# A gated delta-rule layer: the mix product as two half-height array tiles, its matrix in two halves, and a shared PSUM bank

## The chip, the cores and the metric

The kernel runs on one core of one Trainium2 chip. The metric is the device time of one execution in microseconds (us). TensorE (PE) multiplies, VectorE (DVE) and ScalarE (ACT) work on its results in PSUM, GpSimd (POOL) works on SBUF alone, SyncE (SP) issues most transfers. The engines run side by side, each through its own list of instructions, and wait for each other by counting semaphores. PSUM has eight banks of 512 fp32 values per partition. In the profile's words PE is the matmul itself and PEld the load of its weights, a separate instruction that can run ahead of the matmul before it.

## The reference

128 sequences of 32 tokens and 256 channels pass a layer with two residual parts. What matters here is the first:

```
x' = weights[conditions] applied to x               # one 32x32 matrix per sequence
qkv = x' W_qkv ; z = x' W_z                          # 16 q/k heads, 32 v heads, 128 wide
conv = silu(causal convolution of qkv, 4 taps)
q, k = l2norm(q), l2norm(k) ; beta = sigmoid(.) ; decay = exp(-exp(A) softplus(.))
state = state * decay ; delta = (v - k state) * beta
state = state + k (x) delta ; o = q state            # for 32 steps in a row
y = o * silu(z) ; y = y * rsqrt(mean(y^2) + 1e-6) * norm_w
out = y W_out ; x = x + out
x = x + ffn(lora(x))                                 # the second part
```

All arithmetic is fp32 or split into a high and a low part that together carry fp32.

## The kernel before

The recurrence of one sequence and one head is a 32x32 lower triangular matrix ("mix") from the values v to the outputs o. GpSimd solves for these matrices, and TensorE applies them: o = v mix. Four sequences of 32 tokens make a *quad* of 128 tokens, and their four 32x32 blocks lie on the diagonal of a 128x128 matrix, with zeros elsewhere (`mixbuf`, zeroed once). One chunk is four quads, 512 tokens.

After a first stage the work runs in 16 *periods*, one for each q/k head, and a period in 16 *slots* (`slot(j)` in every engine's program): 8 chunks times 2 value heads. Periods 0 to 12 and the first half of 13 also compute q and k for a head three periods ahead, half a head's chunk per slot; the last 40 slots don't. In slot s, the order written by hand is:

- TensorE: `v_proj` of slot s+1 into bank psA (six matmuls of 512 columns), `qk_half` into psS (six), `turn_v` (four 128x128 transposes of the convolved v into psT), `z_proj` into psB (six), in every second slot `prods_of` (products of q and k in tiles of 32 array columns), `sums_of` (sums of y squared of slot s-1, also in tiles of 32 columns), `apply_mix` (four fp32 products of 128x128 into psO, two passes of the array each), and `out_proj` of slot s-1 into psW (twelve of 256 columns).
- ScalarE: `silu_half`, `y_parts` of s-1 (high part and square of y, both read from PSUM), `tap_v`, `tap_half`, `v_to_tokens` (SiLU of the turned v from psT into `vtok`), `gate` (SiLU of z from psB), `mean_square`, `rows_out`.
- VectorE: `add_out` of s-2, `y_rest` of s-1, `conv_v` (three taps of the convolution of v, each on the result of the one before), `conv_half` (three taps for q or k), `gate_y` (o times the gate, in place in psO).
- GpSimd: the small root `rstd_of` for each slot, and between them the solve for the next period.
- SyncE: `load_mix_parts` brings a period's mix blocks from DRAM into `mixbuf`, 28 quads once the period before has nearly done with them, the last 4 after it.

`apply_mix` of slot s waits for `vtok` of s and for `y_low`, that is for the last reader of psO in slot s-1.

Of the kernel before, what the change touches and what calls it, by code (L numbers as in the profile page):

```python
# [36 lines left out]
def build_program(nc, x, itok_set, itok_ad, cond_w, w_qk, w_vz, w_o, w_ab, gate_col, norm_w,  # L37
                  lora_w, lora_a, lora_b, scal_col, ad_col, w1, w3, w2, had, ident_in, out):
    with ExitStack() as ctx:
# [19 lines left out]
        mixf = mixbuf[:, :].bitcast(F32)  # L59
        mixT = mixf.rearrange("p (v q t) -> p v q t", v=NV, q=NQUAD)  # L60
        prods = solve[:, 0:T * RW].rearrange("p (i c) -> p i c", c=RW)
# [41 lines left out]
        def bank(name, n=1):  # L103
            return ctx.enter_context(nc.psum_tensor(name, [P, 512 * n], F32))
        psA, psB, psT, psO, psR, psS = (bank(n) for n in ("psA", "psB", "psT", "psO", "psR", "psS"))
        psW = bank("psW", 2)
        psRv = psR[:, 0:QC * RW].rearrange("p (q c) -> p q c", c=RW)
        ps_sums = psR[:, QC * RW:QC * RW + QC]
        psQ = psS
        yT = psO[:, :]  # L110
        psWv = psW[:, :].rearrange("p (q o) -> p q o", o=HID)
# [26 lines left out]
            "o_mm", "y_ready", "y_sq", "out_mm", "ms_ready", "rstd_ready", "acc_done"))  # L138
        sum_mm, ld_mix_end, wo_split, taps_set = map(sem, ("sum_mm", "ld_mix_end", "wo_split", "taps_set"))
        ld_ffn, had_mm, had_ev, had_add, w2_ready, w_high, w_low, lora_high, lora_low, msk = map(sem, (  # L140
# [114 lines left out]
        def _(sp):  # L255
# [51 lines left out]

            def load_mix(kk, q0, q1, loaded):
                src = mix_d[kk].rearrange("(q b) v s t -> b v s q t", b=QB)
                for b in range(QB):  # L310
                    for v in range(NV):
                        sp.dma_start(mixT[32 * b:32 * b + 32, v, q0:q1, 32 * b:32 * b + 32],
                                     src[b, v, :, q0:q1]).then_inc(loaded, 16)

            def load_mix_parts(kk):

                sp.wait_ge(st_mix, (kk + 1) * 16)
                if kk:
                    sp.wait_ge(o_mm, kk * NU + 1 - NV)
                load_mix(kk, 0, NQUAD - QC, ld_mix)  # L320
                if kk:
                    sp.wait_ge(o_mm, kk * NU + 1)
                load_mix(kk, NQUAD - QC, NQUAD, ld_mix_end)

# [27 lines left out]
            sp.wait_ge(zero_mix, 1)  # L352
            load_mix_parts(0)
            products(NCH)
            load_prods(1)
            load_betas(1)
            for i in range(NKH - 1):
                load_vz(i + 1)
                if i + 2 < NKH:
                    sp.wait_ge(diff_ready, i + 2)  # L360
                    load_decays(i + 2)
                if i + 4 < NKH:
                    load_qk(i + 4)
                store_mix(i + 1)
                if i + 2 < NKH:
# [3 lines left out]
                load_mix_parts(i + 1)  # L369

# [305 lines left out]
        def _(pe):  # L676
# [113 lines left out]

            def apply_mix(u, v, c):
# [17 lines left out]
            def period(i, n_qk, n_before):  # L809
# [3 lines left out]
                def slot(j):  # L813
                    s, c, v = i * NU + j, j // 2, j % 2
                    if j < NU - 1:
                        if j == 0:
                            pe.wait_ge(wvz_ready, i * 4 + 3)
                        v_proj(s + 1, 1 - v, (j + 1) // 2 * CH)
                    elif not last:
                        pe.wait_ge(wvz_ready, i * 4 + 5)  # L820
                        v_proj(s + 1, 0, 0)
                    if c < n_qk:
# [3 lines left out]
                    turn_v(s, v)  # L826
                    if j < NV:
                        pe.wait_ge(wvz_ready, i * 4 + (2, 4)[j])
                    z_proj(s, v, c * CH)
                    done = half_of(i, j, n_qk, n_before)  # L830
                    if done and done[1] == 1:
                        pe.wait_ge(ms_ready, s - 1 if not first or j else 0)
                        prods_of(done[0], 0)
                    before = half_of(i, j - 1, n_qk, n_before) if j else None
                    if before and before[1] == 1:
                        pe.wait_ge(rows_ev, before[0] + 2)
                    if not (first and j == 0):
                        sums_of(s - 1)
                    if j == 0:
                        pe.wait_ge(ld_mix, (i + 1) * (16 * QB * NV))  # L840
                    if j == NU - NV:
                        pe.wait_ge(ld_mix_end, (i + 1) * (16 * QB * NV))
                    apply_mix(s, v, c * CH)
# [105 lines left out]
        def _(act):  # L949
# [134 lines left out]
            def gate(u):  # L1084
                act.wait_ge(z_mm, u + 1)
                act.wait_ge(y_ready, u + 1)
                act.activation(gateT[:, :], psB[:, :], ACT.Silu).then_inc(z_ready, 1)  # L1087

            def y_parts(u, par):
                act.wait_ge(y_ready, u + 1 + 1)  # L1090
                act.wait_ge(out_mm, u)
                act.activation(y_hi[par], yT, ACT.Copy).then_inc(y_high, 1)  # L1092
                act.wait_ge(sum_mm, u)
                act.activation(ysq[:, :], yT, ACT.Square).then_inc(y_sq, 1)

# [41 lines left out]
            def period(i, n_qk, n_before):  # L1137
# [3 lines left out]
                def slot(j):  # L1141
# [8 lines left out]
                    if not (last and j == NU - 1):  # L1150
                        tap_v(s + 1, 1 - v)
                    if done and done[1] == 0:
                        square_q(done[0], 0)
# [4 lines left out]
                    if j == 2 and not first:  # L1158
                        wo_high(i, 1)
                    v_to_tokens(s)  # L1160
                    gate(s)
# [84 lines left out]
        def _(dve):  # L1246
# [35 lines left out]
            def conv_qk(w, par):  # L1282
                banks, bufs = qk_banks[par], qk_conv[par]
                for n in range(3):
                    for a in range(2):
                        if n == 0:
                            dve.wait_ge((q_tap, k_tap)[a], w + 1)
                        else:
                            dve.wait_ge(qk_chain, w * 4 + (2 * n - 1 + a))
                        tap(bufs[a], banks[a], taps_qk[:, a, :], n + 1).then_inc(  # L1290
                            qk_chain if n < 2 else (q_conv, k_conv)[a], 1)

            def conv_v(u, v):
                dve.wait_ge(v_tap, u + 1)
                for j in (1, 2, 3):
                    if j > 1:
                        dve.wait_ge(v_chain, u * 2 + j)
                    ins = tap(conv[:, v, :], psA, taps_v[:, v, :], j)
                    ins.then_inc(v_chain if j < 3 else v_conv, 1)

            def gate_y(u):
                dve.wait_ge(o_mm, u + 1 + 1)
                dve.wait_ge(z_ready, u + 1 + 1)
                dve.wait_ge(y_low, u + 1)
                dve.tensor_tensor(yT, psO[:, :], gateT[:, :], ALU.mult).then_inc(y_ready, 1)  # L1305

# [8 lines left out]
            def y_rest(u, par):  # L1315
                dve.wait_ge(y_sq, u + 1)
                dve.tensor_tensor(y_lo[par], yT, y_hi[par].bitcast(F32), ALU.subtract).then_inc(y_low, 1)

# [10 lines left out]

            def conv_half_of(w, a):  # L1330
                dve.wait_ge((q_tap, k_tap)[a], w + 1)
                for n in range(3):
                    if n:
                        dve.wait_ge(qk_chain, w * 4 + (2 * a + n))
                    tap(conv_half[:, :], psQ, taps_qk[:, a, :], n + 1).then_inc(
                        qk_chain if n < 2 else (q_conv, k_conv)[a], 1)

# [20 lines left out]
            def period(i, n_qk, n_before):  # L1358
# [3 lines left out]
                def slot(j):  # L1362
# [3 lines left out]
                    if not (first and j == 0):  # L1366
                        y_rest(s - 1, 1 - v)
                    if not (last and j == NU - 1):
                        conv_v(s + 1, 1 - v)
                    if j in (1, 2) and not first:  # L1370
                        wo_rest_half(i, j - 1)
                    if c < n_qk:
                        conv_half_of(i * NCH + (EARLY + c), v)
                    gate_y(s)
# [171 lines left out]
```

## Time and profile before

| | us |
|---|---|
| median of 3 runs (2566.56 to 2570.66) | 2570.2 |
| the profiled execution | 2569.33 |
| its span | 2567.5 |
| TensorE busy | 2417.3 (94%) |
| VectorE busy | 1951.5 (76%) |
| GpSimd busy | 1829.6 (71%) |
| ScalarE busy | 1418.5 (55%) |

The span is what the profiler saw between the first and the last instruction; 1.8 us of the execution lie outside. The periods run from about 228 us to about 2210 us, and the second part of the layer follows.

### The profile page before, as it was taken

How to read it: one execution, taken by the hardware profiler on the slowest of the kernel's cores; microseconds unless marked ns; L12 is line 12 of the kernel's file. 1: busy time of each engine (PE TensorE's matmuls, PEld its weight loads, DVE VectorE, ACT ScalarE, POOL GpSimd, SP SyncE). 2: the span in 40 equal slices, each digit the busy share in tenths (PEclk: the TensorE clock that was granted, in tenths of full speed). 3: DMA queues.
4: the chain of work that ended last, by engine and by line, in shares of the span. 5: the costliest groups of instructions: out<-in, count | busy, mean ns of one | idle time of the engine just before them, and what ended most of it. 6: DMA issues, size and time to landing. Idle time of an engine off the chain costs nothing.

```text
span 2567.5 us, 71463 instructions
## 1 busy us (share of the span) xinstructions
PE 2417.3 (94%) x29120; PEld 2060.6 (80%) x29120; DVE 1951.5 (76%) x3293; ACT 1418.5 (55%) x2774; POOL 1829.6 (71%) x1831
## 2 busy tenths in 40 slices
PE   5574999999999999999999999999999989899998
PEld 4463888888888888888888888888887778788887
DVE  3676888888888888888888888888886778632221
ACT  2763566666666666666666666666664444323231
POOL 2287979797979797979797979797979872432222
PEclk9787999999999999999999999999999999999999
DMA  3232020303030303030303030302021111000000
GB/s 114 67 101 66 14 73 15 73 15 73 15 73 15 73 16 73 14 73 14 73 14 73 14 73 14 73 21 67 24 59 43 27 34 61 1 9 16 8 16 17
DMA packets 244637, 110.12 MB, mean 43 GB/s; under 512 B 220080, under 2 KB 233136, under 8 KB 239792
## 3 DMA queue, kind: packets, MB, share of 16 engines
q1 hardware_dynamic: 176608, 88.31, 13.3%
q10 hardware_dynamic: 67584, 17.05, 2.9%
q8 instruction: 217, 3.56, 0.6%
q14 instruction: 84, 0.69, 0.1%
q0 software_dynamic: 144, 0.52, 0.1%
HBM read 65.74 MB, written 40.11 MB: 41 GB/s over the span
## 4 chain that ended last, share of the span: by engine, by line
PE 69%; POOL 11%; issue 11%; ACT 4%; DVE 4%; DMA 1%; SPq 0%; POOLq 0%; ACTq 0%; DVEq 0%
PE psW L806 12%; PE psA L684 12%; PE psB L684 12%; PE psS L684 11%; PE psO L796 9%; PE psT L777 4%; POOL solve L233 3%; POOL step_tmp L231 3%; POOL mixbuf L663 3%; PE psR L787 3%; PE psR L725 2%; DVE conv L1280 1%; PE psR L731 1%; PE psW L880 1%; POOL rstd L577 1%
## 5 line engine op out<-in xcount | busy, mean ns | idle before, releaser
L1311 DVE SCALAR_TENSOR_TENSOR acc<-psW,rstd,acc 128x256 f32<-128x256 f32 x1024 | 424.5, 477 | 184.2 <-POOL rstd L577 106.6
L1280 DVE SCALAR_TENSOR_TENSOR conv<-psA,taps_v,conv 128x496 f32<-128x496 f32 (+2 forms) x768 | 548.7, 714 | 19.2 <-ACT conv L1063 1.2
L1280 DVE SCALAR_TENSOR_TENSOR conv_half<-psS,taps_qk,conv_half 128x496 f32<-128x496 f32 (+2 forms) x648 | 463.0, 715 | 15.2
L233 POOL TENSOR_TENSOR solve<-solve,step_tmp 128x62 f32<-128x62 f32 (+17 forms) x496 | 441.9, 891 | 38.9
L577 POOL TENSOR_TENSOR rstd<-ms,half 128x4 f32<-128x4 f32 x256 | 258.0, 1008 | 264.6 <-ACT ms L1098 264.5
L231 POOL TENSOR_TENSOR step_tmp<-solve 128x62 f32<-128x62 f32 (+17 forms) x496 | 408.8, 824 | 29.4
L806 PE MATMUL psW<-wo_hi,y_halves 128*128 128x256 f32 x2048 | 401.8, 294 | 4.2 <-DVE acc L1311 1.9
L796 PE MATMUL psO<-mixbuf,vtok 128*128 128x128 f32 x2048 | 298.1, 289 | 52.1 <-DMA mixbuf<-mix_d 33.7
L806 PEld LDWEIGHTS psW<-wo_hi,y_halves 128*128 128x128 f32 x2048 | 318.1, 192 | 7.6 <-DVE wo_lo L1327 5.6
L796 PEld LDWEIGHTS psO<-mixbuf,vtok 128*128 128x128 f32 x2048 | 249.6, 192 | 58.1 <-DMA mixbuf<-mix_d 34.1
L806 PE MATMUL psW<-wo_lo,y_halves 128*128 128x256 f32 x1024 | 290.9, 284 | 0.0
L1077 ACT ACTIVATE qkT<-conv_half 128x512 f32<-128x512 f32 x216 | 136.0, 630 | 252.1 <-DVE conv_half L1280 252.1
L1063 ACT ACTIVATE conv<-psA,taps_v 128x512 f32<-128x512 f32 x256 | 176.0, 687 | 150.8 <-PE psA L684 149.9
L663 POOL TENSOR_TENSOR mixbuf<-conv,mixbuf 128x512 fp32r<-128x512 f32 x64 | 85.7, 1338 | 237.1 <-ACT mixbuf L1228 237.1
L1087 ACT ACTIVATE gateT<-psB 128x512 f32<-128x512 f32 x256 | 152.5, 596 | 146.1 <-PE psB L684 146.1
L684 PE MATMUL psB<-xhi,wvz_hi 128*128 128x512 f32 x512 | 223.9, 437 | 0.0
L684 PE MATMUL psA<-xhi,wvz_hi 128*128 128x512 f32 x512 | 204.1, 399 | 0.7 <-DVE conv L1280 0.7
L684 PE MATMUL psA<-xlo,wvz_hi 128*128 128x512 f32 x512 | 203.9, 398 | 0.0
L684 PE MATMUL psA<-xhi,wvz_lo 128*128 128x512 f32 x512 | 203.4, 397 | 0.0
L1092 ACT ACTIVATE y_halves<-psO 128x512 fp32r<-128x512 f32 x256 | 151.9, 593 | 92.2 <-DVE psO L1305 90.2
L684 PE MATMUL psB<-xlo,wvz_hi 128*128 128x512 f32 x512 | 202.3, 395 | 0.0
L1305 DVE TENSOR_TENSOR psO<-psO,gateT 128x512 f32<-128x512 f32 x256 | 177.4, 693 | 32.1 <-PE psO L796 31.8
(258 smaller groups left out, 5619.4 us busy)
## 6 DMA issues: line engine op xcount, KB each, us to landing
prods_d<-rows ACTq DMA_DIRECT2D x128, 130.0 KB, 3.0
solve<-prods_d SPq DMA_DIRECT2D x16, 1040.0 KB, 7.4
mix_d<-solve SPq DMA_DIRECT2D x16, 1024.0 KB, 4.8
mixbuf<-mix_d SPq DMA_DIRECT2D x128, 112.0 KB, 3.5
wvz_in<-in_w_vz SPq DMA_DIRECT2D x16, 516.0 KB, 5.2
wqk_in<-in_w_qk SPq DMA_DIRECT2D x16, 260.0 KB, 2.7
solve<-in_x SPq DMA_DIRECT2D x8, 512.0 KB, 4.0
wo_in<-in_w_o SPq DMA_DIRECT2D x16, 256.0 KB, 5.4
```

The costliest lines, as they stand in the source:

```text
L231: return (lambda: eng.tensor_tensor(tmp, dec[:, vs, 0:r, r].unsqueeze(3).broadcast_to([P, heads, r, n]), mix[:, vs, r, r:T].unsqueeze(2).b ...
L233: lambda: eng.tensor_tensor(rows_, rows_, tmp, ALU.subtract))
L577: pool.tensor_tensor(rstd[:, par, :], ms[:, par, :], half[:, 0:QC], ALU.pow).then_inc(rstd_ready, 1)
L663: pool.tensor_tensor(hidh[1][:, m, :], hidf[:, m % 2, :], hidh[0][:, m, :].bitcast(F32), ALU.subtract).then_inc(hid_low, 1)
L684: mm = pe.matmul(ps, w[:, k0 + k, :], m[:, k, cols], start=(n == 0), stop=(n == 3 * KH - 1))
L796: mm = pe.matmul(psO[:, q * P:(q + 1) * P], vtok[:, q * P:(q + 1) * P], mixf[:, m0:m0 + P], start=True, stop=True)
L806: mm = pe.matmul(psWv[:, q, :], y[:, cols], w[:, v, :], start=(n == 0), stop=(n == 2))
L1063: act.activation(conv[:, v, :], psA[:, :], ACT.Copy, scale=taps_v[:, v, TAPS - 1:TAPS]).then_inc(v_tap, 1)
L1087: act.activation(gateT[:, :], psB[:, :], ACT.Silu).then_inc(z_ready, 1)
L1280: return dve.scalar_tensor_tensor(d, s, w[:, TAPS - 1 - j:TAPS - j], d, ALU.mult, ALU.add)
L1305: dve.tensor_tensor(yT, psO[:, :], gateT[:, :], ALU.mult).then_inc(y_ready, 1)
L1311: last = dve.scalar_tensor_tensor(acc[:, quad + q, :], psWv[:, q, :], rstd[:, par, q:q + 1], acc[:, quad + q, :], ALU.mult, ALU.add)
```

## The change

The mix product of a quad becomes two products, one for each half of its 128 tokens. Each uses 64 rows of the array (the tokens of two sequences), 128 columns of weights (`vtok`, as before) and 64 columns of moving data. The two halves write to two different banks: psO and psB are now one tensor `psOB` of two banks, and each bank holds 256 of the 512 columns of o. The mix matrix needs only 64 columns per quad, so one period's fill half of `mixbuf`, and even and odd periods have a half each; its load is one piece, and waits only for the period two before. As psB is taken, z goes into psT, after the turned v has been read from there; `z_proj` moves behind `sums_of`, `turn_v` ahead of `qk_half`, and ScalarE's `v_to_tokens` ahead of `square_q` and `tap_half`. VectorE's six taps alternate: v, v, q/k, v, q/k, q/k. What reads o takes it from two banks in runs of 64.

```
@@ buffers
-        mixT = mixf.rearrange("p (v q t) -> p v q t", v=NV, q=NQUAD)
+        HP = P // 2
+        mixT = mixf.rearrange("p (k v q t) -> p k v q t", k=2, v=NV, q=NQUAD)
-        psA, psB, psT, psO, psR, psS = (bank(n) for n in ("psA", "psB", "psT", "psO", "psR", "psS"))
+        psA, psT, psR, psS = (bank(n) for n in ("psA", "psT", "psR", "psS"))
+        psOB = bank("psOB", 2)
+        psO, psB = psOB[:, 0:CH], psOB[:, CH:2 * CH]
+        psZ = psT
+        o_rows = psOB[:, :].rearrange("p (r c) -> p r c", r=2)[:, :, 0:CH // 2]
+        yT = o_rows.rearrange("p r (q t) -> p q r t", t=HP)
@@ SyncE
+            def load_mix(kk):
+                sp.wait_ge(st_mix, (kk + 1) * 16)
+                if kk > 1:
+                    sp.wait_ge(o_mm, (kk - 1) * NU + 1)
...
+                        t0 = b * T % HP
+                        sp.dma_start(mixT[32 * b:32 * b + 32, kk % 2, v, :, t0:t0 + T], src[b, v]).then_inc(ld_mix, 16)
@@ TensorE
             def z_proj(u, v, c):
-                pe.wait_ge(z_ready, u + 1)
-                three(psB[:, :], wvz_hi, wvz_lo, 4 * v + 2, bass.ds(c, CH)).then_inc(z_mm, 1)
+                pe.wait_ge(v_tok, u + 1 + 1)
+                three(psZ[:, :], wvz_hi, wvz_lo, 4 * v + 2, bass.ds(c, CH)).then_inc(z_mm, 1)
             def turn_v(u, v):
                 pe.wait_ge(v_conv, u + 1 + 1)
-                pe.wait_ge(v_tok, u + 1)
+                pe.wait_ge(z_ready, u + 1)
@@ apply_mix
                 for q in range(QC):
-                    m0 = v * (NQUAD * P) + c + q * P
-                    mm = pe.matmul(psO[:, q * P:(q + 1) * P], vtok[:, q * P:(q + 1) * P],
-                                   mixf[:, m0:m0 + P], start=True, stop=True)
+                    for r in range(2):
+                        ps = slice(r * HP, (r + 1) * HP)
+                        mm = pe.matmul(o_rows[:, r, q * HP:(q + 1) * HP], vtok[ps, q * P:(q + 1) * P],
+                                       mixT[ps, k, v, quad + q, :], start=True, stop=True)
@@ VectorE
+                    v_tap_of(*v_args, 1)
+                    v_tap_of(*v_args, 2)
+                    half_tap_of(*half_args, 0)
+                    v_tap_of(*v_args, 3)
+                    half_tap_of(*half_args, 1)
+                    half_tap_of(*half_args, 2)
```

On TensorE, one slot of period 0 without products of q and k, before (psT takes the turned v, psB takes z, psR the sums, psO the mix product, psW the output projection; a number behind x counts equal rows):

```order
L684 MATMUL psS<-xlo,wqk_hi 128x512
L777 MATMUL psT<-ident,conv 128x128 [waits v_tok,v_conv]
L777 MATMUL psT<-ident,conv 128x128 x3
L684 MATMUL psB<-xhi,wvz_hi 128x512 [waits z_ready,wvz_ready]
...
L684 MATMUL psB<-xlo,wvz_hi 128x512
L787 MATMUL psR<-ones,ysq 32x1 [waits ms_ready,y_sq]
L787 MATMUL psR<-ones,ysq 32x1 x15
L796 MATMUL psO<-mixbuf,vtok 128x128 [waits y_low,v_tok]
L796 MATMUL psO<-mixbuf,vtok 128x128 x3
L806 MATMUL psW<-wo_hi,y_halves 128x256 [waits y_low,acc_done,wo_ready]
```

The same slot on TensorE now:

```order
L780 MATMUL psT<-ident,conv 128x128 [waits z_ready,v_conv]
L780 MATMUL psT<-ident,conv 128x128 x3
...
L687 MATMUL psS<-xlo,wqk_hi 128x512
L790 MATMUL psR<-ones,ysq 32x1 [waits ms_ready,y_sq]
L790 MATMUL psR<-ones,ysq 32x1 x15
L687 MATMUL psT<-xhi,wvz_hi 128x512 [waits v_tok,wvz_ready]
...
L687 MATMUL psT<-xlo,wvz_hi 128x512
L801 MATMUL psOB<-mixbuf,vtok 128x64 [waits y_low,v_tok]
L801 MATMUL psOB<-mixbuf,vtok 128x64 x7
L811 MATMUL psW<-wo_hi,y_halves 128x256 [waits y_low,acc_done,wo_ready]
```

The z projection now stands between the sums and the mix product and waits for `v_tok`, the turned v's last reader; the mix product is eight matmuls of 64 columns in place of four of 128.

On VectorE, the taps of one slot in period 0, before (conv is v's buffer, conv_half that of q or k):

```order
L1280 SCALAR_TENSOR_TENSOR conv<-psA,taps_v,conv 128x16x31 [waits v_tap]
L1280 SCALAR_TENSOR_TENSOR conv<-psA,taps_v,conv 128x16x30 [waits v_chain]
L1280 SCALAR_TENSOR_TENSOR conv<-psA,taps_v,conv 128x16x29 [waits v_chain]
L1280 SCALAR_TENSOR_TENSOR conv_half<-psS,taps_qk,conv_half 128x16x31 [waits q_tap]
L1280 SCALAR_TENSOR_TENSOR conv_half<-psS,taps_qk,conv_half 128x16x30 [waits qk_chain]
L1280 SCALAR_TENSOR_TENSOR conv_half<-psS,taps_qk,conv_half 128x16x29 [waits qk_chain]
L1305 TENSOR_TENSOR psO<-psO,gateT 128x512 [waits y_low,z_ready,o_mm]
```

And the same place on VectorE now:

```order
L1283 SCALAR_TENSOR_TENSOR conv<-psA,taps_v,conv 128x16x31 [waits v_tap]
L1283 SCALAR_TENSOR_TENSOR conv<-psA,taps_v,conv 128x16x30 [waits v_chain]
L1283 SCALAR_TENSOR_TENSOR conv_half<-psS,taps_qk,conv_half 128x16x31 [waits q_tap]
L1283 SCALAR_TENSOR_TENSOR conv<-psA,taps_v,conv 128x16x29 [waits v_chain]
L1283 SCALAR_TENSOR_TENSOR conv_half<-psS,taps_qk,conv_half 128x16x30 [waits qk_chain]
L1283 SCALAR_TENSOR_TENSOR conv_half<-psS,taps_qk,conv_half 128x16x29 [waits qk_chain]
L1312 TENSOR_TENSOR psOB<-psOB,gateT 128x4x2x64 [waits y_low,z_ready,o_mm]
```

The first tap of q or k has moved ahead of the last tap of v; the gate's product has the same elements in another pattern.

## Rows read from the trace of the kernel before

**Rows 1.** Windows of three stretches (us, busy us per engine, count, granted clock, DMA share):

```profile
360.00:1945.00 1585.00, 1583.94 (x21215) 1353.59 (x21214) 1408.81 (x2424) 1012.73 (x2013) 1337.61 (x1350) 1.00 0.18 43
1945.00:2106.00 161.00, 142.69 (x1494) 121.72 (x1493) 110.87 (x204) 71.69 (x150) 143.30 (x150) 0.95 0.13 35
2106.00:2206.00 100.00, 99.19 (x1126) 84.54 (x1125) 81.89 (x149) 49.14 (x102) 34.15 (x31) 1.00 0.15 46
```

**Rows 2.** The same windows, for the mix product's line L796 alone (PE, PEld):

```profile
360.00:1945.00 1585.00, 231.77 (x1600) 193.71 (x1600) 1.00 0.18 43
1945.00:2106.00 161.00, 26.09 (x176) 22.12 (x176) 0.95 0.13 35
2106.00:2206.00 100.00, 18.64 (x129) 15.62 (x130) 1.00 0.15 46
```

**Rows 3.** Timeline of TensorE's matmuls in one slot (start us, length us, count):

```profile
1013.15 0.60 PE L777 MATMUL psT<-ident,conv 128*128 128x128 f32 x4
1013.50 0.48 PE L684 MATMUL psB<-xhi,wvz_hi 128*128 128x512 f32 x1
...
1014.52 0.40 PE L684 MATMUL psB<-xhi,wvz_lo 128*128 128x512 f32 x1
1014.75 0.40 PE L684 MATMUL psB<-xlo,wvz_hi 128*128 128x512 f32 x1
1015.08 0.43 PE L787 MATMUL psR<-ones,ysq 128*32 128x1 f32 x32
1015.44 1.16 PE L796 MATMUL psO<-mixbuf,vtok 128*128 128x128 f32 x8
1016.36 0.48 PE L806 MATMUL psW<-wo_hi,y_halves 128*128 128x256 f32 x2
```

**Rows 4.** Timeline of the weight loads in the same slot:

```profile
1013.15 0.36 PEld L777 LDWEIGHTS psT<-ident,conv 128*128 128x128 f32 x3
1013.47 0.19 PEld L684 LDWEIGHTS psB<-xhi,wvz_hi 128*128 128x128 f32 x1
...
1015.08 0.35 PEld L787 LDWEIGHTS psR<-ones,ysq 128*32 128x32 f32 x32 [0.37 <-issue]
1015.44 0.97 PEld L796 LDWEIGHTS psO<-mixbuf,vtok 128*128 128x128 f32 x8
1016.33 0.30 PEld L806 LDWEIGHTS psW<-wo_hi,y_halves 128*128 128x128 f32 x2
```

**Rows 5.** Weight loads by line, 360 to 1900 us (busy, mean ns | idle before, releaser):

```profile
L787 PEld LDWEIGHTS psR<-ones,ysq 128*32 128x32 f32 x6208 | 70.3, 112 | 35.8 <-issue 35.7
L725 PEld LDWEIGHTS psR<-qkT 128*32 128x32 f32 x3104 | 47.8, 110 | 35.2 <-issue 35.2
```

**Rows 6.** Timeline of TensorE, products of q and k in another slot:

```profile
1006.37 0.65 PE L725 MATMUL psR<-qkT 128*32 128x64 f32 x32
1006.84 0.45 PE L731 MATMUL psR<-ones,sqq 128*32 128x1 f32 x32
```

**Rows 7.** VectorE's taps of v by line, 360 to 1900 us:

```profile
L1280 DVE SCALAR_TENSOR_TENSOR conv<-psA,taps_v,conv 128x496 f32<-128x496 f32 (+2 forms) x582 | 415.8, 714 | 13.7
```

**Rows 8.** Timeline of TensorE in one of the last 16 slots:

```profile
2161.92 0.60 PE L777 MATMUL psT<-ident,conv 128*128 128x128 f32 x4
```

**Rows 9.** Timeline of ScalarE there:

```profile
2162.12 0.69 ACT L1063 ACTIVATE conv<-psA,taps_v 128x512 f32<-128x512 f32 x1 [0.99 <-PE psA L684]
2162.70 0.59 ACT L1082 ACTIVATE vtok<-psT 128x512 f32<-128x512 f32 x1
```

**Rows 10.** TensorE's waits, 1945 to 2206 us (us in total, times, longest):

```profile
PE psO L796 <- DVE y_halves L1317: 17.2, 16, 2.1
```

**Rows 11.** The page: the mix product's group, and the mix matrix's transfers:

```profile
L796 PE MATMUL psO<-mixbuf,vtok 128*128 128x128 f32 x2048 | 298.1, 289 | 52.1 <-DMA mixbuf<-mix_d 33.7
mixbuf<-mix_d SPq DMA_DIRECT2D x128, 112.0 KB, 3.5
```

More of the change, by code:

```diff
@@ L109, in build_program, with as_y @@
         psQ = psS
-        yT = psO[:, :]
+        psZ = psT
+        o_rows = psOB[:, :].rearrange("p (r c) -> p r c", r=2)[:, :, 0:CH // 2]
+        yT = o_rows.rearrange("p r (q t) -> p q r t", t=HP)
+        def as_y(a):
+            return a.rearrange("p (q r t) -> p q r t", r=2, t=HP)
         psWv = psW[:, :].rearrange("p (q o) -> p q o", o=HID)
@@ L138, in build_program @@
             "o_mm", "y_ready", "y_sq", "out_mm", "ms_ready", "rstd_ready", "acc_done"))
-        sum_mm, ld_mix_end, wo_split, taps_set = map(sem, ("sum_mm", "ld_mix_end", "wo_split", "taps_set"))
+        sum_mm, wo_split, taps_set = map(sem, ("sum_mm", "wo_split", "taps_set"))
         ld_ffn, had_mm, had_ev, had_add, w2_ready, w_high, w_low, lora_high, lora_low, msk = map(sem, (
@@ L306, in store_mix @@
                              solve[:, X0:X0 + NV * T * T]).then_inc(st_mix, 16)
-            def load_mix(kk, q0, q1, loaded):
+            def load_mix(kk):
+                sp.wait_ge(st_mix, (kk + 1) * 16)
+                if kk > 1:
+                    sp.wait_ge(o_mm, (kk - 1) * NU + 1)
                 src = mix_d[kk].rearrange("(q b) v s t -> b v s q t", b=QB)
@@ L311, in load_mix @@
                     for v in range(NV):
[L312 to L323, printed above, removed]
+                        t0 = b * T % HP
+                        sp.dma_start(mixT[32 * b:32 * b + 32, kk % 2, v, :, t0:t0 + T], src[b, v]).then_inc(ld_mix, 16)
             def load_qk(n):
@@ L352, in _ @@
             sp.wait_ge(zero_mix, 1)
-            load_mix_parts(0)
+            load_mix(0)
             products(NCH)
@@ L368, in _ @@
                     load_betas(i + 2)
-                load_mix_parts(i + 1)
+                load_mix(i + 1)
             sp.wait_ge(wqk_ready, 2 * NKH)
@@ L789, in sums_of, with apply_mix @@
                 mm.then_inc(sum_mm, 1)
-            def apply_mix(u, v, c):
+            def apply_mix(u, k, v, quad):
                 pe.wait_ge(v_tok, u + 1 + 1)
@@ L821, in slot @@
                         v_proj(s + 1, 0, 0)
+                    turn_v(s, v)
                     if c < n_qk:
@@ L825, in slot @@
                         qk_half(i * NCH + (EARLY + c), v, (c + AHEAD) % NCH * CH)
[L826 to L829, printed above, removed]
                     done = half_of(i, j, n_qk, n_before)
@@ L838, in slot @@
                         sums_of(s - 1)
+                    if j < NV:
+                        pe.wait_ge(wvz_ready, i * 4 + (2, 4)[j])
+                    z_proj(s, v, c * CH)
                     if j == 0:
                         pe.wait_ge(ld_mix, (i + 1) * (16 * QB * NV))
-                    if j == NU - NV:
-                        pe.wait_ge(ld_mix_end, (i + 1) * (16 * QB * NV))
-                    apply_mix(s, v, c * CH)
+                    apply_mix(s, i % 2, v, c * QC)
                     if not (first and j == 0):
@@ L1086, in gate @@
                 act.wait_ge(y_ready, u + 1)
-                act.activation(gateT[:, :], psB[:, :], ACT.Silu).then_inc(z_ready, 1)
+                act.activation(gateT[:, :], psZ[:, :], ACT.Silu).then_inc(z_ready, 1)
             def y_parts(u, par):
@@ L1091, in y_parts @@
                 act.wait_ge(out_mm, u)
-                act.activation(y_hi[par], yT, ACT.Copy).then_inc(y_high, 1)
+                act.activation(as_y(y_hi[par]), yT, ACT.Copy).then_inc(y_high, 1)
                 act.wait_ge(sum_mm, u)
-                act.activation(ysq[:, :], yT, ACT.Square).then_inc(y_sq, 1)
+                act.activation(as_y(ysq[:, :]), yT, ACT.Square).then_inc(y_sq, 1)
             def mean_square(u, par):
@@ L1151, in slot @@
                         tap_v(s + 1, 1 - v)
+                    v_to_tokens(s)
                     if done and done[1] == 0:
@@ L1159, in slot @@
                         wo_high(i, 1)
-                    v_to_tokens(s)
                     gate(s)
@@ L1291, in conv_qk, with v_tap_of @@
                             qk_chain if n < 2 else (q_conv, k_conv)[a], 1)
+            def v_tap_of(u, v, j):
+                if j == 1:
+                    dve.wait_ge(v_tap, u + 1)
+                else:
+                    dve.wait_ge(v_chain, u * 2 + j)
+                tap(conv[:, v, :], psA, taps_v[:, v, :], j).then_inc(v_chain if j < 3 else v_conv, 1)
             def conv_v(u, v):
-                dve.wait_ge(v_tap, u + 1)
                 for j in (1, 2, 3):
[L1296 to L1299, printed above, removed]
+                    v_tap_of(u, v, j)
             def gate_y(u):
@@ L1304, in gate_y @@
                 dve.wait_ge(y_low, u + 1)
-                dve.tensor_tensor(yT, psO[:, :], gateT[:, :], ALU.mult).then_inc(y_ready, 1)
+                dve.tensor_tensor(yT, yT, as_y(gateT[:, :]), ALU.mult).then_inc(y_ready, 1)
             def add_out(u, par, quad):
@@ L1316, in y_rest @@
                 dve.wait_ge(y_sq, u + 1)
-                dve.tensor_tensor(y_lo[par], yT, y_hi[par].bitcast(F32), ALU.subtract).then_inc(y_low, 1)
+                dve.tensor_tensor(as_y(y_lo[par]), yT, as_y(y_hi[par].bitcast(F32)), ALU.subtract).then_inc(y_low, 1)
             def wo_rest():
@@ L1328, in wo_rest_half, with half_tap_of, convs @@
                                          wo_hi[:, v, :].bitcast(F32), ALU.mult, ALU.subtract).then_inc(wo_ready, 1)
[L1330 to L1336, printed above, removed]
+            def half_tap_of(w, a, n):
+                if n == 0:
+                    dve.wait_ge((q_tap, k_tap)[a], w + 1)
+                else:
+                    dve.wait_ge(qk_chain, w * 4 + (2 * a + n))
+                tap(conv_half[:, :], psQ, taps_qk[:, a, :], n + 1).then_inc(
+                    qk_chain if n < 2 else (q_conv, k_conv)[a], 1)
+            def convs(v_args, half_args):
+                if half_args is None:
+                    if v_args is not None:
+                        conv_v(*v_args)
+                elif v_args is None:
+                    for n in range(3):
+                        half_tap_of(*half_args, n)
+                else:
+                    v_tap_of(*v_args, 1)
[4 more added lines that the diff above has]
+                    half_tap_of(*half_args, 2)
             def help_solve(kk):
@@ L1367, in slot @@
                         y_rest(s - 1, 1 - v)
-                    if not (last and j == NU - 1):
-                        conv_v(s + 1, 1 - v)
                     if j in (1, 2) and not first:
                         wo_rest_half(i, j - 1)
-                    if c < n_qk:
-                        conv_half_of(i * NCH + (EARLY + c), v)
+                    convs(None if last and j == NU - 1 else (s + 1, 1 - v),
+                          (i * NCH + (EARLY + c), v) if c < n_qk else None)
                     gate_y(s)
```

## The prediction

> **What bounds the kernel now.** I read first the busy times in windows, which divide the span into stretches with different limits. From 360 to 1945 us TensorE is busy 1583.94 of 1585 us at a granted clock of 1.00, the 2.4 GHz level, while VectorE is busy 1408.81 us [rows 1]. The mix product's line has 1600 passes there, eight to a slot [rows 2], so 200 slots of 7.93 us, in which TensorE has no idle time and VectorE 0.88 us. In this stretch TensorE's own list is the time. The 22 slots after it (176 passes) take 7.3 us each although they no longer project q and k: TensorE is busy 142.7 of 161 us, and 17.2 us of the rest are the mix product waiting for VectorE's `y_rest` [rows 1, 2, 10]. The last 16 (129 passes in 100 us) are TensorE's again, 6.2 us each [rows 1, 2].
>
> Then I read one slot on TensorE in order of time, beside its weight loads, because a busy matmul row does not say whether streaming or loading sets its pace. Three things are to be seen. First, four transposes stream 128 columns in one pass, yet three loads take 0.32 us to the next one's start, 0.107 us each; the mix product streams two passes per load, and its eight loads go from 1015.44 to 1016.33, 0.111 us each [rows 4]. With half the streaming the pace was the same: a load of 128 columns takes about 0.107 us, and the mix product stands at that floor already. Second, when the array goes from full tiles to tiles of 32 columns the loader stands still for 0.37 us [rows 4]; over a stretch this costs 35.7 us in one half of the slots and 35.2 us in the other, where the products of q and k come first [rows 5]. For the matmuls it is less: z's pitch is 0.23 us (1014.52 to 1014.75), so the next could start at 1014.98, and the first load of the sums begins at 1015.08 [rows 3, 4]: 0.10 us. Third, behind such a switch the first load is not hidden: the mix product's first load starts at 1015.44, right after the sums' loads end at 1015.43, and its matmuls can only follow it. From the mix product to the output projection nothing is lost: that load starts at 1016.33, under the last pass [rows 4].
>
> **The change part by part.**
>
> *The mix product itself.* It had 8 loads of 128 columns with 128 columns of moving data each; it gets 16 loads of 128 columns, on 64 rows each, with 64 columns of moving data. No row shows a half-height tile. If the two halves work side by side, the block is 8 pairs at the loader's 0.107 to 0.111 us: what it took before. Only the last pass is shorter, by what a pass of 64 columns saves: in the products of q and k, 32 passes of 64 columns in four tiles go from 1006.37 to 1006.84, 0.059 us for a group of four [rows 6], against 0.111, so 0.05 us. If the halves load one after the other, 8 loads more: +0.86 us. If a half-height load takes half as long, the pair falls to the 0.059 us of [rows 6]: 8 x 0.052 = -0.42 us. I take the middle, -0.05, because the transposes show the load as the floor and their row is the nearest: the weights have 128 columns in both.
>
> The Trainium skill says on this, in "TensorE: Matmul & The Clock Gate", section "LDWEIGHTS (loading the stationary operand)", that a load's time goes with its columns and that 32 rows load no faster than 128; the page's figure for the 128 columns agrees with the 0.107 us of [rows 4]. The same skill's "TensorEngine Tiling (Array Packing)", section "Theoretical Speedup", promises up to twofold for a contraction of at most 64; that would be the third rival below. No row here has a half-height tile, so none decides between them.
>
> *The switches.* Before, a slot has two: full to narrow ahead of the sums (or of the products of q and k), narrow to full ahead of the mix product. After, it has four: full to narrow behind `qk_half`, narrow to full ahead of z, full to half-height, and half-height to full ahead of the output projection. The two new ones cost 0.10 us of standing still each if they behave as full to narrow does [rows 3, 4], or nothing if a half-height tile needs no switch. Of first loads that are not hidden there was one, the mix product's; there will be three, z's, the mix product's and the output projection's: 2 x 0.107 more. Sum per slot: 0.20 + 0.21 - 0.05 = +0.36 us.
>
> "TensorEngine Tiling (Array Packing)", section "Key Properties" in the Trainium skill, has a rule that speaks against the change: a change of tiling mode drains the array. For narrow tiles the trace agrees (0.37 us of loader idle). By the rule the half-height tile pays as well, which is the forecast; without it the first rival holds.
>
> *z in the turned v's bank.* z now waits for `v_to_tokens` of its own slot; behind z the mix product, the output projection and the next v projection are queued. Where q and k are still projected, those six matmuls (6 x 0.23 = 1.4 us) and the sums lie between the transposes and z. In the last 40 slots only the sums do. There the transposes start at 2161.92 and take 4 x 0.107; with 0.10 for the switch and 0.36 for the sums (1015.08 to 1015.44) z could load at 2162.81, but ScalarE copies v from 2162.70 for 0.59 us, to 2163.29 [rows 3, 8, 9]. With the wake-up z is about 0.6 us late in each. With q and k it has 1.4 - 0.5 = 0.9 us to spare, which covers ScalarE's usual lateness.
>
> *VectorE, ScalarE, GpSimd.* The alternation takes away at most the pauses between dependent taps, 13.7 us on v's in 1540 us [rows 7] and as much again on those of q and k: 0.14 us per slot of an engine that has 0.88 idle. Alternating lets v's last tap end 0.71 us later (one tap, [rows 7]), and its reader comes in the next slot. Reading o in runs of 64 from two banks is shown in no row; five instructions per slot do it, and up to 0.7 us of VectorE's idle time hides a loss, nothing gains by it. `mean_square` moves behind a later gate by some 0.5 us, and what it feeds, `add_out`, also waits for the output projection behind the mix product. All of this at zero while TensorE sets the pace.
>
> *The mix matrix's load.* One piece in place of two. TensorE waits for it once, 33.7 us in the first period [rows 11], which is the first solve's. The piece is 128 KB in place of 112, so by size the 3.5 us to landing become 4.0: +0.5 us once.
>
> *The sum.* Slots with q and k are 13 x 16 + 8 = 216; all but the first pay: 215 x 0.36 = 77 us. The last 16 slots pay 0.36 + 0.6: 15 us. The 24 between would pay 23, but TensorE idles 161 - 142.7 = 18.3 us there, so 5. With the load, 98 us. The profiled execution took 2569.33, within 1 us of the median of 2570.2; 2569 + 98 = 2667 us.
>
> **The rivals.**
>
> 1. *A half-height tile needs no switch.* Then z's first exposed load replaces the mix product's, the mix product is 0.05 shorter, and 215 slots give -11 us; z's lateness in the last 16 slots gives +10 and in the others up to +5. About 2573, no change. For it: nothing in the trace compares heights. Against: the only change of tile in the trace costs time in every slot. A mixture (halved loads but full switches, -0.42 + 0.36 + the end) lands near here too, at 2575.
> 2. *The two halves load one after the other*, so the change doesn't do what it says. +0.36 + 0.86 per slot over 256 slots is +312: about 2880. Against: the sums' 32 loads of 32 columns take 0.35 us, 0.011 each [rows 4], while by columns one takes 0.107 / 4 = 0.027: loads of different tiles do run side by side, at least for columns.
> 3. *Faster.* The half-height load is short, or hides under the other half's product, and no switch is paid. -0.42 - 0.05 per slot takes TensorE to 7.46 us; VectorE needs 1408.81 / 200 + 0.14 = 7.18, so TensorE still sets the pace: 215 x -0.47 = -101, and +3 at the end where z's lateness eats it: 2471. It decides as soon as a pair costs under about 0.06 us and the switches under 0.15 us together; with one of the two new switches paid, 0.21 of the 0.47 is gone, and it is 2515. Against: [rows 4], where half the streaming bought nothing.
>
> **How the numbers follow.** The forecast has 0.50 and its own range is 2635 to 2705 (0.25 to 0.50 us per slot). Rival 1 has 0.19, of which a third falls within 0.2%, a third on each side; 0.2% is about 5 us, what a measurement of this kernel tells from no change. Rival 2 has 0.12, rival 3 0.16 with times from 2471 to 2550, and 0.03 is left for what I have not thought of, slower most likely. Faster: 0.16 + 0.06 = 0.22; same 0.07; slower 0.71. The range leaves out rival 2 and the lower half of rival 3: 2500 to 2715.
>
> **What would show it.** In the changed profile the mix product's weight loads should come in pairs at 0.11 us a pair with about 0.3 us of loader idle ahead of the mix product and of the output projection; pitches of 0.06 or of 0.11 for each single load mean rivals 3 or 2, and a load of the mix product under z's last matmul means rival 1. TensorE's windows should show about 8.3 us a slot in the long stretch, and in the last 16 slots z should wait for `vtok`, some 7.0 us a slot. The forecast is wrong as a whole if TensorE's windows are not longer per slot at the same granted clock.

## The result, and the profile after

The changed kernel takes 2675.3 us (median of 4 runs, 2675.08 to 2677.47) against 2569.0 for the kernel before (4 runs; the table above has the first 3): a ratio of 1.0418, with a 95% interval of 1.0405 to 1.0432. It is slower by 106 us; 2667 us was predicted.

On the page of the changed kernel stand the busy times and the mix product's groups (total us and mean ns, then the idle time before the group and what ended most of it):

```profile
PE 2505.6 (94%) x31168; PEld 2060.9 (77%) x31168; DVE 1932.0 (72%) x3293; ACT 1406.7 (53%) x2774; POOL 1833.4 (69%) x1831
...
L801 PEld LDWEIGHTS psOB<-mixbuf,vtok 64*128 64x128 f32 x4096 | 249.6, 188 | 134.6 <-issue 99.1
L801 PE MATMUL psOB<-mixbuf,vtok 64*128 64x64 f32 x4096 | 284.7, 279 | 40.6 <-DMA mixbuf<-mix_d 35.0
```

TensorE's share is 94%, as it was before, so the share says nothing of what made the kernel slower. The loader's group does: it stood still for 99.1 us ahead of the mix product with the releaser "issue", that is, with nothing in the profile that it waited for.

The windows of all engines (columns as in [rows 1]; the last two follow the same 22 and 16 slots to where they lie now):

```profile
360.00:1945.00 1585.00, 1574.51 (x21676) 1288.00 (x21676) 1323.95 (x2310) 950.61 (x1914) 1274.40 (x1287) 1.00 0.16 41
2036.00:2202.00 166.00, 148.00 (x1676) 120.59 (x1677) 111.83 (x204) 72.39 (x151) 141.77 (x148) 0.98 0.13 35
2202.00:2312.00 110.00, 102.50 (x1210) 83.92 (x1209) 79.00 (x144) 47.32 (x98) 33.86 (x31) 1.00 0.13 41
```

The same windows for the mix product's line alone, which now has 16 passes to a slot:

```profile
360.00:1945.00 1585.00, 210.65 (x3040) 184.40 (x3040) 1.00 0.16 41
2036.00:2202.00 166.00, 24.41 (x352) 21.66 (x352) 0.98 0.13 35
2202.00:2312.00 110.00, 17.74 (x256) 15.52 (x256) 1.00 0.13 41
```

In the long stretch 3040 / 16 = 190 slots stand where 200 stood [rows 2]: 8.34 us a slot in place of 7.93, at the same granted clock of 1.00, with TensorE busy for 1574.51 of 1585 us. (The count of slots in a window is good to about half a slot, 0.02 us per slot.) The 22 slots take 7.55 us each in place of 7.3, the last 16 take 6.9 in place of 6.2. VectorE, ScalarE and GpSimd have the same work in a longer time, so none of them has become the bound.

Counted from start to start of the mix product, and so without the windows' edges (slots counted from 0): slots 1 and 215 are 1695.2 us apart before (238.5 to 1933.7) and 1782.3 now (241.3 to 2023.6), 87.1 more or 0.41 a slot. From slot 215 to 239, at 2108.2 before and 2202.7 now, it is 4.6 more. From there to the last, at 2205.9 and 2313.2, it is 12.8 more, 0.80 a slot.

TensorE's weight loads in one slot with products of q and k (start us, length us; in brackets idle time before, and what ended it), to be laid beside [rows 4]:

```profile
1064.63 0.38 PEld L790 LDWEIGHTS psR<-ones,ysq 128*32 128x32 f32 x32
1065.03 0.19 PEld L687 LDWEIGHTS psT<-xhi,wvz_hi 128*128 128x128 f32 x1
...
1066.62 0.97 PEld L801 LDWEIGHTS psOB<-mixbuf,vtok 64*128 64x128 f32 x16 [0.36 <-issue]
1067.66 0.30 PEld L811 LDWEIGHTS psW<-wo_hi,y_halves 128*128 128x128 f32 x2
```

and its matmuls in the same slot:

```profile
1065.03 0.50 PE L687 MATMUL psT<-xhi,wvz_hi 128*128 128x512 f32 x1
1065.37 0.40 PE L687 MATMUL psT<-xhi,wvz_lo 128*128 128x512 f32 x1
1065.60 0.39 PE L687 MATMUL psT<-xlo,wvz_hi 128*128 128x512 f32 x1
...
1066.30 0.40 PE L687 MATMUL psT<-xlo,wvz_hi 128*128 128x512 f32 x1
1066.63 1.11 PE L801 MATMUL psOB<-mixbuf,vtok 64*128 64x64 f32 x16
1067.66 0.51 PE L811 MATMUL psW<-wo_hi,y_halves 128*128 128x256 f32 x2
```

Three things cost time. z's first load is bare, behind the sums: its first two matmuls are 0.34 us apart, the next two 0.23. From z's last matmul to the mix product's first load are 0.32 us where the pitch is 0.23. And from the mix product's first load to the output projection's are 1.04 us, where it was 0.89 [rows 4]. That is 0.11 + 0.09 + 0.15 = 0.35 us in each slot of the long stretch.

### The profile page after: what moved, and what is told of

Its sections match the earlier page's. It is cut to its first block, busy times and chain, and to the rows that moved or that the text cites. A ratio compares the mean times of both kernels' runs of the same rounds, so it can differ in the third digit from the quotient of the medians.

```text
span 2673.4 us, 75430 instructions
## 1 busy us (share of the span) xinstructions
PE 2505.6 (94%) x31168; PEld 2060.9 (77%) x31168; DVE 1932.0 (72%) x3293; ACT 1406.7 (53%) x2774; POOL 1833.4 (69%) x1831
## 4 chain that ended last, share of the span: by engine, by line
PE 68%; issue 11%; POOL 10%; ACT 6%; DVE 3%; DMA 1%; SPq 0%; POOLq 0%; ACTq 0%; DVEq 0%
PE psT L687 14%; PE psW L811 13%; PE psA L687 11%; PE psS L687 10%; PE psOB L801 8%; PE psT L780 3%; POOL solve L242 3%; POOL step_tmp L240 3%; POOL mixbuf L666 3%; PE psR L790 2%; PE psR L728 2%; DVE conv L1283 1%; PE psR L734 1%; ACT vtok L1085 1%; PE psW L883 1%
## 5 line engine op out<-in xcount | busy, mean ns | idle before, releaser
L1283 DVE SCALAR_TENSOR_TENSOR conv<-psA,taps_v,conv 128x496 f32<-128x496 f32 (+2 forms) x768 | 546.6, 712 | 11.5 <-ACT conv L1066 1.0
L1090 ACT ACTIVATE gateT<-psT 128x512 f32<-128x512 f32 x256 | 152.9, 597 | 395.6 <-PE psT L687 395.6
L801 PEld LDWEIGHTS psOB<-mixbuf,vtok 64*128 64x128 f32 x4096 | 249.6, 188 | 134.6 <-issue 99.1
L801 PE MATMUL psOB<-mixbuf,vtok 64*128 64x64 f32 x4096 | 284.7, 279 | 40.6 <-DMA mixbuf<-mix_d 35.0
L687 PE MATMUL psT<-xhi,wvz_hi 128*128 128x512 f32 x512 | 229.6, 448 | 30.4 <-ACT vtok L1085 30.4
L1312 DVE TENSOR_TENSOR psOB<-psOB,gateT 128x512 f32<-128x512 f32 x256 | 177.6, 694 | 69.3 <-PE psOB L801 69.3
L687 PE MATMUL psT<-xhi,wvz_lo 128*128 128x512 f32 x512 | 202.7, 396 | 0.0
L687 PE MATMUL psT<-xlo,wvz_hi 128*128 128x512 f32 x512 | 202.3, 395 | 0.0
```

What stands on the lines that cost most here:

```text
L687: mm = pe.matmul(ps, w[:, k0 + k, :], m[:, k, cols], start=(n == 0), stop=(n == 3 * KH - 1))
L801: mm = pe.matmul(o_rows[:, r, q * HP:(q + 1) * HP], vtok[ps, q * P:(q + 1) * P], mixT[ps, k, v, quad + q, :], start=True, stop=True)
L1090: act.activation(gateT[:, :], psZ[:, :], ACT.Silu).then_inc(z_ready, 1)
L1283: return dve.scalar_tensor_tensor(d, s, w[:, TAPS - 1 - j:TAPS - j], d, ALU.mult, ALU.add)
L1312: dve.tensor_tensor(yT, yT, as_y(gateT[:, :]), ALU.mult).then_inc(y_ready, 1)
```

## The experiments

**The order and the shared bank, without the tiles.** This kernel has the changed order on TensorE, ScalarE and VectorE and z in the turned v's bank, but the old mix product and mix matrix. As a short diff against the changed kernel:

```
-                    for r in range(2):
-                        ps = slice(r * HP, (r + 1) * HP)
-                        mm = pe.matmul(o_rows[:, r, q * HP:(q + 1) * HP], vtok[ps, q * P:(q + 1) * P],
-                                       mixT[ps, k, v, quad + q, :], start=True, stop=True)
+                    mm = pe.matmul(psO[:, q * P:(q + 1) * P], vtok[:, q * P:(q + 1) * P],
+                                   mixf[:, m0:m0 + P], start=True, stop=True)
```

> The kernel before with everything of the change but the half-height tiles: z in the turned v's bank, z behind the sums, the order on ScalarE, the alternating taps; the mix product stays four full products in one bank, its matrix as before. Theory S (the two new array switches and the loads behind them are the cost): the long stretch keeps its 7.93 us per slot, since z's first load is now bare in place of the mix product's; z's wait for the copied v costs about 0.5 us in the last 40 slots and 0.7 us once a period, together some 15 to 25 us: 2585 to 2595. Rival R (the shared bank and the new order are the cost, the tiles are free): 2640 to 2675.

2602.5 us, a ratio of 1.0135 [1.0118, 1.0152] to the kernel before: +32 us. So the half-height tiles proper, with the bank pair and the mix matrix in halves, cost the other 73. The long stretch with its mix product alone, and TensorE's waits in it (total us, times, longest):

```profile
360.00:1945.00 1585.00, 208.45 (x1584) 207.30 (x1584) 1.00 0.17 43
```

```profile
PE psT L685 <- ACT vtok L1083: 11.2, 26, 0.6
PE psR L726 <- ACT qkT L1078: 4.4, 13, 0.4
PE psA L685 <- DVE conv L1281: 2.3, 13, 0.2
```

1584 / 8 = 198 slots of 8.00 us. From slot 1 to slot 215 it is 1716.7 us by the starts (240.9 to 1957.6), 21.5 more than before. In the kernel before, this window shows no wait of TensorE; the three new ones make 17.9 us, most of the 21.5. Over the whole run z's wait for the copied v is 30.2 us. That this comes close to the whole loss of 32 is chance: in the last 40 slots z's wait partly stands in for the wait for `y_halves`, which falls from 17.2 to 11.5 us. The loss is above the expected range, which had nothing for the two smaller waits.

**z ahead of the products and sums again, with the tiles kept.** Against the changed kernel, in the slot:

```
+                    if j < NV:
+                        pe.wait_ge(wvz_ready, i * 4 + (2, 4)[j])
+                    z_proj(s, v, c * CH)
                     done = half_of(i, j, n_qk, n_before)
...
-                    z_proj(s, v, c * CH)
```

> The changed kernel with z_proj put back ahead of the sums, so that the narrow sums go straight over to the half-height mix product: three switches of the array per slot in place of four, and z's first load hidden under the matmuls before it. Theory S: 0.10 + 0.107 = 0.2 us less in each of 215 slots, -44 us; z waits longer for v where no q and k lie between, +10 to +16: about 2645. Rival R (the cost is z's wait for its bank): z comes earlier and waits more, so 2680 or more.

2654.6 us, 1.0334 [1.0317, 1.0351]: 21 us better than the changed kernel. The loads of one slot without products, and the wait:

```profile
1060.73 0.35 PEld L790 LDWEIGHTS psR<-ones,ysq 128*32 128x32 f32 x32 [0.37 <-issue]
1061.10 0.97 PEld L801 LDWEIGHTS psOB<-mixbuf,vtok 64*128 64x128 f32 x16
```

```profile
PE psT L687 <- ACT vtok L1085: 54.7, 54, 2.3
```

One switch fewer: the mix product follows the sums with no idle time of the loader, and the long stretch's slots fall from 8.34 to 8.17 us (3104 / 16 = 194). From mix product to mix product two neighbouring slots take 7.65 and 8.45 us where the changed kernel takes 7.85 and 8.66, so 0.2 us each. 215 x 0.2 = 43 us are gained, of which z's wait takes 54.7 - 30.4 = 24 back. A switch with its bare load is worth the 0.2 us of the prediction.

**The two halves in turn.** All products of one half (rows 0 to 63), then all of the other:

```
-                for q in range(QC):
-                    for r in range(2):
+                for r in range(2):
+                    for q in range(QC):
```

> The changed kernel with the two loops of the mix product exchanged: the four products of the lower 64 rows first, then the four of the upper 64 rows, so that neighbours in the list use the same tile. Theory S (the two halves load side by side, 0.11 us a pair, and a tile alone is bound by its own loads): 8 more loads of 0.107 us behind each other, +0.86 us in each of 256 slots, about 2890. Rival (loads of a half-height tile are short and the order of the tiles is indifferent): 2675.

2786.0 us, 1.0846 [1.0828, 1.0864]: 111 us slower than the changed kernel. The loader in one slot:

```profile
1104.28 1.47 PEld L801 LDWEIGHTS psOB<-mixbuf,vtok 64*128 64x128 f32 x16 [0.36 <-issue]
1105.82 0.30 PEld L811 LDWEIGHTS psW<-wo_hi,y_halves 128*128 128x128 f32 x2
```

and windows of 0.44 us over this block, for the mix product's line (PE and PEld, with the instructions that run in each):

```profile
1104.25:1104.69 0.44, 0.40 (x4) 0.41 (x4) 1.00 0.00 0
1104.69:1105.13 0.44, 0.44 (x10) 0.44 (x9) 1.00 0.00 0
1105.13:1105.57 0.44, 0.44 (x9) 0.44 (x8) 1.00 0.15 37
```

The same three windows from the start of the changed kernel's block:

```profile
1057.92:1058.36 0.44, 0.40 (x8) 0.40 (x8) 1.00 0.00 0
1058.36:1058.80 0.44, 0.44 (x14) 0.44 (x12) 1.00 0.00 0
1058.80:1059.24 0.44, 0.27 (x6) 0.13 (x4) 1.00 0.19 37
```

The block takes 1.54 us in place of 1.04. With loads of one half only, four start in the first 0.44 us, 0.11 us each; where the halves take turns it is eight, in pairs. So a half-height load is as slow as a full one, and the changed kernel holds its pace because two run side by side. What was expected of this run, a block with all sixteen loads in single file, was too much: after the first 0.44 us the count doubles. The trace's single records show two sequences of eight matmuls, each at 0.11 us, the first from 1104.286 and the second from 1104.787; the first's sixth to eighth start after the second has begun (1104.893, 1105.004, 1105.116). The records don't name the rows, but loads of one half alone go at 0.11 us each, and the second sequence ends with the block's last matmul, so I read it as the second half, started with three matmuls of the first half still ahead of it in the list. About half of the overlap was lost, not all. (215 to 256 slots of 0.50 would be 108 to 128; z's wait fell from 30.4 to 18.4 us, all of it behind the long stretch.)

**Half the streaming, with full tiles.** The kernel before, with only the first 64 of the 128 moving columns of each quad's matrix; half of o is left out:

```
-                    mm = pe.matmul(psO[:, q * P:(q + 1) * P], vtok[:, q * P:(q + 1) * P],
-                                   mixf[:, m0:m0 + P], start=True, stop=True)
+                    mm = pe.matmul(psO[:, q * P:q * P + P // 2], vtok[:, q * P:(q + 1) * P],
+                                   mixf[:, m0:m0 + P // 2], start=True, stop=True)
```

> The kernel before, with only the first 64 of each 128 moving columns in the mix product (the other half of o is left out): the weights and their loads stay, the streaming is halved. Theory S (the load of 128 columns is the floor): only the last pass gets shorter, -0.05 us in 256 slots, about 2556. Rival (streaming is the floor): 8 passes shorter by 0.05 us each, -0.4 us a slot, about 2465.

2570.9 us, 1.0007 [0.9998, 1.0017]: no change. The loader's row for the block:

```profile
1009.65 0.97 PEld L796 LDWEIGHTS psO<-mixbuf,vtok 128*128 128x128 f32 x8
```

Eight loads still take the 0.97 us of [rows 4] with half the columns behind each. Even the 0.05 us that I expected of the last pass is not there: the output projection's first load, of 0.107 us by [rows 4], stands where the shorter pass ends.

**The taps alone.** The kernel before, with VectorE's taps in the new order:

```
+                    v_tap_of(*v_args, 2)
+                    half_tap_of(*half_args, 0)
+                    v_tap_of(*v_args, 3)
+                    half_tap_of(*half_args, 1)
```

> The kernel before with the alternating taps on VectorE alone. Theory S: TensorE sets the pace, VectorE loses some pauses between its taps and gains idle time, no change: within 3 us of 2570. Rival (VectorE's list decides somewhere): 13.7 + 13.7 us of pauses between dependent taps could come back, 2545 to 2565; or, where v's last tap is now late, 2575 and more.

2569.1 us, 1.0001 [0.9992, 1.001]. The group of [rows 7] here:

```profile
L1280 DVE SCALAR_TENSOR_TENSOR conv<-psA,taps_v,conv 128x464 f32<-128x464 f32 (+2 forms) x582 | 414.1, 712 | 6.9
```

The pauses fall from 13.7 to 6.9 us, and the time doesn't move: VectorE has room.

**A switch taken out of the kernel before.** In the slots without products of q and k the sums were all that needed narrow tiles. There they become four products with full tiles, with the squares rounded to one fp32r part so that each is a single pass:

```
+                    mm = pe.matmul(ps_sums2[:, 2 * q:2 * q + 2], ysq[:, q * P:(q + 1) * P].bitcast(F32R), ones_r[:, 0:2],
+                                   start=True, stop=True)
...
-                        sums_of(s - 1)
+                        if done and done[1] == 1:
+                            sums_of(s - 1)
+                        else:
+                            sums_full(s - 1)
```

> The kernel before with one switch of the array fewer: in slots without products of q and k the sums of squares are four full tiles of 128 columns in one fp32r pass (the squares rounded to fp32r) in place of 32 narrow ones, so such a slot has no switch at all. By their own length the sums get longer: 4 loads of 0.107 = 0.43 us for 0.36. Theory S: the switch (0.10) and the bare load behind it (0.107) go, so -0.14 us in some 150 slots, -20 us: about 2550. Rival (a switch costs nothing beyond the narrow block itself): +0.07 a slot, 2580.

2563.3 us, 0.9979 [0.997, 0.9988]: 5 us faster than the kernel before, the fastest of all, but a quarter of the 20 us expected. The loads of one such slot, and TensorE's wait at the end of the periods (1940 to 2210 us):

```profile
1014.66 0.65 PEld L803 LDWEIGHTS psR<-ones_r,ysq 128*128 128x128 f32 x4
1015.23 0.97 PEld L812 LDWEIGHTS psO<-mixbuf,vtok 128*128 128x128 f32 x8
```

```profile
PE psO L812 <- DVE y_halves L1336: 20.0, 17, 2.7
```

No pause stands ahead of the sums. Their loads start with z's last matmul, at 1014.66, and from there to the mix product's first load it is 0.57 us where it was 0.69 [rows 3, 4]: four full loads take 0.14 us each, and all the narrow ones took 0.35. From mix product to mix product this slot is 0.09 us shorter (7.41 for 7.50) and its neighbour with products 0.02 longer (8.30 for 8.28): a mean of 0.035, over 215 slots 7.5 us. At the end the wait of [rows 10] grew from 17.2 to 20.0, which takes part of it back.

## Why the prediction was right

*What sets the pace.* TensorE's list does, and the long stretch shows it: same clock, other engines with more room.

*The mix product itself.* Pairs at the pace of one full load, as taken. The experiment in turn shows that a single half-height load takes 0.11 us, so neither the halved load of the third rival nor the second rival's one-after-the-other holds. Whether the last pass is shorter by 0.05 us stays open: with full tiles half the columns gained nothing. On "TensorEngine Tiling (Array Packing)" in the Trainium skill: section "Key Properties" lets tiles load and multiply independently, and the pairs agree; section "Theoretical Speedup" would have given up to twofold, and the block went from 0.89 to 1.04 us.

*The switches.* The loader stands still for 0.36 us ahead of the mix product's half-height loads, as it does ahead of narrow ones, and 255 of these waits, some of them longer, make the page's 99.1 us. The first rival is wrong. The parts, 0.11 for z's bare load, 0.09 for the switch ahead of the mix product, and 0.15 for its block with the switch behind it (the prediction's 0.10 + 0.107 - 0.05), come to 0.35 us for the 0.36 forecast. By the first experiment the tiles alone cost 87.1 - 21.5 = 66 us in the long stretch. TensorE's waits there shrank by 7 us at the same time, from 17.9 to 10.5, so the tiles' own cost is 73 against 77. One sign failed: some 0.3 us of loader idle were forecast ahead of the output projection too, and the rows show 0.07 (1066.62 + 0.97 to 1067.66).

*z in the turned v's bank* is the term that was too small. TensorE's waits in the changed kernel:

```profile
PE psT L687 <- ACT vtok L1085: 30.4, 66, 0.6
PE psOB L801 <- DMA mixbuf<-mix_d: 35.0, 1, 35.0
PE psOB L801 <- DVE y_halves L1324: 5.4, 8, 1.2
```

Of the 66 waits 39 lie in the last 40 slots, about as forecast, and one in the first period. 26 more come two to a period in 13 periods, where the prediction held that 0.9 us of slack "covers ScalarE's usual lateness". What ScalarE does there, just ahead of the wait:

```profile
1041.11 1.28 ACT L1137 ACT_TABLE_LOAD   x1
1042.40 1.58 ACT L1137 ACTIVATE solve<-solve 128x1024 f32<-128x1024 f32 x2
1044.00 1.28 ACT L1174 ACT_TABLE_LOAD   x1
...
1047.45 0.57 ACT L1085 ACTIVATE vtok<-psT 128x512 f32<-128x512 f32 x1
```

and TensorE's row that waited for it, and that of the next slot:

```profile
1048.07 0.50 PE L687 MATMUL psT<-xhi,wvz_hi 128*128 128x512 f32 x1 [0.58 <-ACT vtok L1085]
...
1056.36 0.50 PE L687 MATMUL psT<-xhi,wvz_hi 128*128 128x512 f32 x1 [0.29 <-ACT vtok L1085]
```

Once a period ScalarE computes exponentials for the solve and loads a function table before and after them, 1.28 us each. From 1041.11 until v is copied at 1048.02 it has no idle time, and what stands behind the second load, the copied v among it, comes late. One slot on it is late again, this time behind VectorE's taps of q or k: ScalarE's row at 1053.55, the next `qkT`, shows 2.85 us of idle time that they ended. 13 x (0.58 + 0.29) = 11 us: an average lateness hid them. With 215 x 0.35 = 75 us they make 86 of the 87 that the long stretch lost, where 77 were forecast. No run takes the table loads away, so their part is read from the trace. The trace of the kernel before had them already:

```profile
1002.57 1.28 ACT L1171 ACT_TABLE_LOAD   x1
...
1006.98 0.57 ACT L1082 ACTIVATE vtok<-psT 128x512 f32<-128x512 f32 x1
```

The transposes of that slot start at 1004.45, so v is copied 3.1 us after their start, where [rows 8, 9] have 1.37.

At the end the term was too large. The last 16 slots were put at 0.36 + 0.6 us each and lost 0.80. z starts 1.43 us after the transposes (2227.75 to 2229.18) where the forecast's sum has 0.89 without the wait: 0.54 late, so the 0.6 was nearly right. (It has 0.1 us for a wake-up that no row showed; here v's copy ends at 2229.13 and z starts 0.05 later.) What is left is 0.26 for 0.36. The prediction took one first load as not hidden before, the mix product's. There was a second, z's behind the transposes, whose first two matmuls are 0.32 us apart and not 0.23:

```profile
2162.27 0.48 PE L684 MATMUL psB<-xhi,wvz_hi 128*128 128x512 f32 x1
2162.59 0.40 PE L684 MATMUL psB<-xhi,wvz_lo 128*128 128x512 f32 x1
```

In the long stretch the projection of q and k now stands behind the transposes and takes that loss over (1062.30 to 1062.62 in the slot above). In the last slots only the sums stand there, and the 0.09 us fall away.

The 24 slots between lost 4.6 us for the 5 forecast, the wait for `y_halves` giving up 17.2 - 5.4 = 12 us of idle time, and the load's wait grew by 1.3 us (33.7 to 35.0) for 0.5. Together 87 + 13 + 5 + 1 = 106.

*The other edits at zero.* The taps are shown to be worth nothing by themselves. The gate's product reads two banks in runs of 64 in 693 ns, as long as before (360 to 1900 us, before and now):

```profile
L1305 DVE TENSOR_TENSOR psO<-psO,gateT 128x512 f32<-128x512 f32 x195 | 135.1, 693 | 13.4 <-PE psO L796 13.3
L1312 DVE TENSOR_TENSOR psOB<-psOB,gateT 128x512 f32<-128x512 f32 x184 | 127.6, 693 | 28.8 <-PE psOB L801 28.8
```

Not tried apart: the mix matrix in two halves. It is inside the 73 us, and nothing in the waits asks more than 1.3 us for it.

## What to carry to other kernels

Before making tiles smaller, see whether streaming or loading sets a product's pace: here, with half the columns to stream the block took the same time, so tiles that halve the work per pass could not gain. Count the changes of tile shape in the instruction order, and price each with the bare load behind it (here 0.2 us). When a product is given a buffer that another engine must first empty, look at that engine's worst slot of a period, not at its usual one; the trace of the kernel before shows it.

## What the runs showed of the hardware

- A load of 64 rows by 128 columns takes as long as one of 128 rows, 0.11 us; two on different rows run side by side at 0.112 us a pair.
- A change from full to half height costs as much as one to narrow tiles: 0.36 us of loader idle, of which the matmuls lose 0.09 us. From half height back to full the loader shows 0.07 us. From narrow to half height the loader shows no pause: in the second experiment the sums' loads run from 1060.73 for 0.35 us, and the mix product's begin at 1061.10.
- Matmuls of two row tiles can start out of list order, as I read the experiment with the halves in turn. "TensorE: Matmul & The Clock Gate" in the Trainium skill says in "Part 3: Packing small matmuls" that matmuls start and end in the list's order; read so, the two sequences there speak against it.
- A switch taken out saves less than 0.2 us if what replaces the narrow tiles loads more: 0.57 in place of 0.69 us for the sums, and 0.09 us from mix product to mix product.
